# Joined value products and plain fp32 first projections in the first attention; the last head's values moved, high halves from PSUM

## The chip, the cores and the metric

The program runs on all 8 cores of one Trainium2 chip. Each core computes 2 of the 16 sequences; nothing is exchanged. The metric is the device time of the slowest core, in microseconds (us), as the median of several runs.

## The reference, cut to what matters

```python
# first layer: 2 sequences a core, x and u: (128, 256), 16 heads of 64
h = concat(Wqkv0 @ x[:, :, :128] + Winj0 @ u[:, :, :128],
           Wqkv1 @ x[:, :, 128:] + Winj1 @ u[:, :, 128:])      # q, k, v: 1024 rows each
score = einsum('bndi,bndj->bnij', q + r_w_bias, k) * 0.125
attn = einsum('bnij,bndj->bndi', softmax(score), v)
x = normalise_over_rows(Wo @ attn + bo + x)
# then two cross attentions over u, 16 heads of 128, one extra key and value each
x = x + CrossAttention_i(LayerNorm_i(x), u, u)                   # i = 1, 2
x = x + gelu(LayerNorm(x) @ w_fc1 + b_fc1) @ w_fc2 + b_fc2
```

## The kernel before

Matrices with weights are multiplied in three rounded passes (`three_pass`, L151): each operand is split into a high half (rounded to fp32r) and a low half (the rest), and high x low, low x high and high x high add up in PSUM. Weights come as pieces of 128 x 1024, or as half-pieces of 512 columns for k and q of head pairs 0 and 1 (`HALVES`), into four raw buffers; SyncE issues them in the order of `PIECES` and waits until the piece four before has been split. ScalarE writes a piece's high half (L497); VectorE takes the first 448 columns of the low half (L710), GpSimd the others (L424). A job of TensorE is one projection out of a piece: `q0`, `k0` (a head pair), `v0` (half, chunk, sequence), `Q`, `K`, `V` of the cross attentions; jobs go to two PSUM banks in turn, the first five (`AHEAD`) to five banks.

The first attention has 16 units: unit s is head pair s // 2 of sequence s % 2. Each engine runs its own list in program order, and semaphores alone tie them together. In step s TensorE (from L1081) issues the scores of s (`scores0`, L980), one job, the transposes of unit s - 1 (L995), the value product of unit s - 2 (`weighted0`, L1010, plain fp32), other jobs, and in every second step the output product of the pair two before (`out_product0`). Scores of s wait until the exponentials of s - 1 are done. ScalarE (from L572) takes in each step the transposed copy of unit s - 2 (L537), in every second step the high half of a pair's values (`av_high`, L542), the evacuation of the step before's k and q jobs, a split, the four exponentials (L589), then evacuations of v jobs (L516). VectorE has the other transposed copy, the low half, the maxima (L816), low halves of q and k, a split, the reciprocals and half the division (L829); GpSimd the other half. `probsT` has two buffers, by sequence. Ahead of step 0 TensorE runs `WARM_UPS` matmuls on constants and then the five jobs of `AHEAD`, which wait for the splits, for x and for u.

Between the stages `BRIDGE` and `BETWEEN` list jobs that TensorE does while a normalisation runs. In each of the three layer norms the transposed rows come back from TensorE (L1027), VectorE and ScalarE write one half each: the scaled value `hT` (L767, L552), from it the rounded high half `hT_hi` (L770, L555) and then VectorE the low halves (L772, L777). Ahead of the last one and behind it TensorE runs `WARM_NORM` and `WARM_TRANSPOSED` matmuls on constants. A cross attention has 20 steps (`STEPS`): at step h TensorE turns head h - 3 (`head_turned`, L1046), scores head h - 1 (L1136), projects, adds the output product of head h - 5 and multiplies the values of head h - 3 (`head_values`, L1055); past step 16 the last heads' output products follow the values. The high and low halves of two heads alternate in the two halves of `av_hi` and `av_lo`, so that the high half of head h waits for the output product of head h - 2 (L641).

## Time and profile before

| | us |
|---|---|
| median of 3 runs (255.68 to 256.21) | 255.83 |
| the profiled execution, its time | 255.84 |
| its span on the slowest core, 7 (others 252.5 to 253.6) | 254.0 |
| TensorE, matmuls busy | 244.1 |
| ScalarE / VectorE / GpSimd busy | 189.5 / 175.7 / 107.7 |

A row of the timeline is one instruction or several alike: start, duration, engine, source line, operation, output<-inputs, shapes, count, and in brackets the idle time before it with what ended it. PE is TensorE, ACT ScalarE, DVE VectorE, POOL GpSimd, SPq SyncE's queue. A plain fp32 matmul stands as two records. Matmul records overlap, so the distance of their starts, not their duration, is what one costs.

### The profile page before, as it was taken

Reading aid. Unit: us, or ns where it says so; the run is one execution under the profiler, and the core shown is the slowest. Engines: PE = TensorE matmul, PEld = TensorE weight load, DVE = VectorE, ACT = ScalarE, POOL = GpSimd, SP = SyncE. Lnnn points to the kernel's source line nnn. Section 1 sums busy time; section 2 is a strip of 40 time slices with the busy share of each in tenths; the row PEclk is TensorE's granted clock in tenths of the full one; section 3 lists DMA queues with packets and bytes.
Section 4 is the critical chain, followed back from the end, with each engine's and each line's share of the span. In section 5 each row is a group of like instructions: output and inputs, shape, how many; then the busy total and the mean of one; then the engine's idle time right before and its main releaser. Section 6 shows DMA issues by size and latency. Waiting matters only on the chain.

```text
span 254.0 us, 5708 instructions; the slowest of 8 cores (252.5 to 254.0 us)
## 1 busy us (share of the span) xinstructions
PE 244.1 (96%) x1966; PEld 220.6 (87%) x1966; DVE 175.7 (69%) x385; ACT 189.5 (75%) x493; POOL 107.7 (42%) x114
## 2 busy tenths in 40 slices
PE   6499999999999999999999999999999999999895
PEld 6488877887787878788999999999999999998895
DVE  1367886869576987558766776976965699965631
ACT  4369986879586897574887878986678899965480
POOL 2275464343143545324474344652268365730100
PEclk9689999999999999999999999999999999999999
DMA  5897344632202224071385334374253457900001
GB/s 142 253 237 239 108 141 131 93 100 83 85 1 85 83 83 143 26 252 55 122 240 165 135 123 144 101 208 129 99 190 110 141 166 210 80 5 0 3 1 41
DMA packets 10076, 30.18 MB, mean 119 GB/s; under 512 B 1120, under 2 KB 2880, under 8 KB 10048
## 3 DMA queue, kind: packets, MB, share of 16 engines
q1 hardware_dynamic: 9616, 28.25, 38.3%
q10 hardware_dynamic: 432, 1.57, 2.5%
q8 instruction: 16, 0.26, 0.4%
q14 instruction: 12, 0.10, 0.2%
HBM read 29.54 MB, written 0.28 MB: 117 GB/s over the span
## 4 chain that ended last, share of the span: by engine, by line
PE 84%; DVE 6%; ACT 4%; DMA 3%; issue 2%; SPq 0%; POOL 0%; ACTq 0%
PE bank L153 18%; PE bank L155 15%; PE bank L154 15%; PE bank L1010 6%; PE bank L980 6%; PE bank L995 5%; PE bank L1055 5%; PE bank L1136 5%; PE bank L1046 3%; DMA u_raw<-in_u 3%; ACT v_sb L648 1%; PE bank L1182 1%; DVE short_lo L710 1%; PE bank L1188 1%; PE bank L1183 1%
## 5 line engine op out<-in xcount | busy, mean ns | idle before, releaser
L424 POOL TENSOR_TENSOR short_lo<-raw,short_hi 128x576 fp32r<-128x576 f32 (+2 forms) x34 | 45.0, 1325 | 49.2 <-ACT short_hi L497 46.8
L497 ACT ACTIVATE short_hi<-raw 128x1024 fp32r<-128x1024 f32 (+1 forms) x34 | 34.4, 1011 | 0.9 <-DMA raw<-in_w_halves 0.9
L447 POOL TENSOR_TENSOR v_sb<-v_sb,c_rsum 128x256 f32<-128x256 f32 x32 | 19.6, 611 | 31.8 <-DVE c_rsum L793 31.8
L710 DVE TENSOR_TENSOR short_lo<-raw,short_hi 128x448 fp32r<-128x448 f32 (+2 forms) x34 | 30.0, 882 | 3.9 <-ACT short_hi L497 3.9
L460 POOL TENSOR_TENSOR pB<-pB,rsumB 128x512 f32<-128x512 f32 x16 | 17.0, 1060 | 34.8 <-DVE pA L829 34.8
L648 ACT ACTIVATE v_sb<-bank,c_nmax 128x129 f32<-128x129 f32 x64 | 23.1, 367 | 8.7 <-DVE c_nmax L886 8.2
L424 POOL TENSOR_TENSOR long_lo<-raw,long_hi 128x384 fp32r<-128x384 f32 (+1 forms) x17 | 20.4, 1202 | 8.3 <-ACT long_hi L497 8.1
L589 ACT ACTIVATE pA<-bank,nmaxA 128x256 f32<-128x256 f32 x32 | 14.9, 472 | 9.4 <-DVE nmaxA L816 9.1
L153 PE MATMUL bank<-q0h,long_hi 128*128 128x256 f32 x64 | 20.6, 322 | 0.4 <-DVE v_sb L735 0.4
L883 DVE COPY v_sb<-bank 128x256 f32<-128x256 f32 x32 | 13.6, 425 | 10.0 <-PE bank L1046 8.9
L1136 PE MATMUL bank<-k_sb,v_sb 128*128 128x129 f32 x128 | 19.9, 277 | 0.2
L816 DVE TENSOR_REDUCE nmaxA<-bank 128x2 f32<-128x512 f32 x16 | 11.0, 688 | 13.0 <-PE bank L980 12.9
L153 PE MATMUL bank<-c_lo,short_hi 128*128 128x256 f32 x64 | 19.3, 302 | 0.1
L524 ACT ACTIVATE k_sb<-bank,small 128x256 f32<-128x256 f32 x32 | 13.5, 475 | 8.0 <-PE bank L155 7.7
L1055 PE MATMUL bank<-v_sb 128*128 128x128 f32 x128 | 19.4, 273 | 0.0
L642 ACT ACTIVATE av_hi<-bank,small 128x256 fp32r<-128x256 f32 x32 | 15.3, 478 | 5.3 <-PE bank L1055 5.3
L153 PE MATMUL bank<-short_lo,c_hi 128*128 128x256 f32 x64 | 18.4, 288 | 0.3 <-ACT k_sb L524 0.3
L153 PE MATMUL bank<-long_lo,av_hi 128*128 128x256 f32 x64 | 18.4, 288 | 0.2 <-DVE av_lo L785 0.2
L785 DVE SCALAR_TENSOR_TENSOR av_lo<-bank,small,av_hi 128x256 fp32r<-128x256 f32 x32 | 15.4, 480 | 4.0 <-ACT av_hi L642 3.4
L497 ACT ACTIVATE long_hi<-raw 128x1024 fp32r<-128x1024 f32 x17 | 18.1, 1062 | 0.0
L154 PE MATMUL bank<-c_hi,short_lo 128*128 128x256 f32 x64 | 18.0, 281 | 0.0
L154 PE MATMUL bank<-q0h,long_lo 128*128 128x256 f32 x64 | 18.0, 281 | 0.0
(162 smaller groups left out, 878.7 us busy)
## 6 DMA issues: line engine op xcount, KB each, us to landing
raw<-in_w SPq DMA_DIRECT2D x47, 512.0 KB, 4.0
raw<-in_w_halves SPq DMA_DIRECT2D x4, 256.0 KB, 5.8
v_sb<-shift_dram ACTq DMA_DIRECT2D x2, 512.0 KB, 5.5
u_raw<-in_out_biases SPq DMA_DIRECT2D x6, 128.0 KB, 9.0
shift<-shift_dram SPq DMA_DIRECT2D x1, 512.0 KB, 6.9
shift<-shift_dram ACTq DMA_DIRECT2D x1, 512.0 KB, 6.4
X<-in_x SPq DMA_DIRECT2D x1, 256.0 KB, 2.7
u_raw<-in_u SPq DMA_DIRECT2D x1, 256.0 KB, 6.6
```

Of the source, the lines that this page charges most:

```text
L153: pe.matmul(out, w_hi, m_lo, start=start, stop=False, skip_group_check=skip)
L154: pe.matmul(out, w_lo, m_hi, start=False, stop=False, skip_group_check=skip)
L155: return pe.matmul(out, w_hi, m_hi, start=False, stop=stop, skip_group_check=skip)
L424: pool.tensor_tensor(lo[:, cut], raw_of(piece)[:, cut], hi[:, cut].bitcast(F32), ALU.subtract).then_inc(split_lo_pool, 1)
L447: pool.tensor_tensor(cp[i][:, :, 0:P], cp[i][:, :, 0:P], factor, ALU.mult).then_inc(norm_done, 1)
L460: pool.tensor_tensor(probs[1][b][:], probs[1][b][:], factor, ALU.mult).then_inc(normB_done, 1)
L497: act.activation(hi[:, cut], raw_of(piece)[:, cut], ACT.Copy).then_inc(split_hi_act, 1)
L648: ins = act.activation(cp[u % 3][:, b, :], SB[u % 2][:, 256 * b:256 * b + P + 1], ACT.Exp, bias=c_nmax[:, u % 3, b:b + 1], accum_out=c_sum ...
L710: dve.tensor_tensor(lo[:, cut], raw_of(piece)[:, cut], hi[:, cut].bitcast(F32), ALU.subtract).then_inc(split_lo_dve, 1)
L785: dve.scalar_tensor_tensor(half_of(av_lo, u), weighted(u), param(ly, BIAS_V, h - 4, 1), half_of(av_hi, u).bitcast(F32), ALU.add, ALU.subtr ...
L1055: ins = pe.matmul(weighted(u)[:, P * b:P * b + P], v_sb[:, b, P * (h - 3):P * (h - 3) + P], cpT[u % 2][:, b, :], start=True, stop=True)
L1136: ins = pe.matmul(SB[u % 2][:, 256 * b:256 * b + P + 1], q_sb[u % 2][:, b, :], k_sb[:, h - 1, b, :], start=True, stop=True)
```

## The change

- The k and q jobs of pairs 0 and 1 are done ahead of step 0 (`project_direct`) as plain fp32 matmuls of the weights as loaded with x and u as loaded, from tiles of their own (`direct`, in a part of `v_sb` that is used later). They are no longer in the ring of pieces. All four half-pieces and then the first four whole pieces are issued by SyncE without a wait. Seven warm-up matmuls stand ahead of them, five more between the x half and the u half of the first job.
- The v jobs of half 0, chunk 0 move from ahead of step 0 into it; q of pair 1 leaves it. The splits of v pieces (0,0) and (0,1) have their whole low half on VectorE. The output weights' piece is split behind the exponentials of step 1 (`SPLIT_LATE`).
- Value products of both sequences of a pair are issued together right behind the scores of every second step; the output product of the pair moves one step later, behind the transposes. `probsT` has four buffers. ScalarE's and VectorE's halves of the pair's values move behind the split of their step.
- The context's load is issued at step 6 instead of at the start; the load of the output bias waits for the direct jobs too.
- In the layer norms the high half is computed from PSUM by the same operation as the full value, ahead of it. `WARM_TRANSPOSED` is 3 instead of 5.
- In the second cross attention the values of the last head are issued in step 17, ahead of the output product of head 13.

```diff
@@ -45,8 +45,11 @@
-SPLIT_AHEAD = HALVES[:3] + [("v0", 0, 0), ("v0", 0, 1)] + HALVES[3:]
-SPLIT_SELF = {0: [("qk", 2)], 1: [("wo0",)], 2: [("qk", 3)], 3: [("v0", 1, 0)], 4: [("qk", 4)], 6: [("qk", 5)],
+DIRECT = HALVES
+SPLIT_AHEAD = [("v0", 0, 0)]
+SPLIT_LATE = {1: [("wo0",)]}
+DVE_ALONE = [("v0", 0, 0), ("v0", 0, 1)]
+SPLIT_SELF = {0: [("v0", 0, 1)], 1: [("qk", 2)], 2: [("qk", 3)], 3: [("v0", 1, 0)], 4: [("qk", 4)], 6: [("qk", 5)],
@@ -64,26 +67,33 @@
-PIECES = SPLIT_AHEAD + in_steps(SPLIT_SELF, UNITS) + SPLIT_BRIDGE + in_steps(SPLIT_CROSS[0], STEPS) + SPLIT_BETWEEN
-PIECES += in_steps(SPLIT_CROSS[1], STEPS)
+RING = SPLIT_AHEAD + in_steps({s: SPLIT_SELF.get(s, []) + SPLIT_LATE.get(s, []) for s in range(UNITS)}, UNITS) + SPLIT_BRIDGE
+RING += in_steps(SPLIT_CROSS[0], STEPS) + SPLIT_BETWEEN + in_steps(SPLIT_CROSS[1], STEPS)
+PIECES = DIRECT + RING
...
-NUMBER = {piece: i for i, piece in enumerate(PIECES)}
+NUMBER = {piece: i for i, piece in enumerate(RING)}
...
-SHORT = [x for x in PIECES if x[0] not in HELD]
-LONG = [x for x in PIECES if x[0] in HELD]
+SHORT = [x for x in RING if x[0] not in HELD]
+LONG = [x for x in RING if x[0] in HELD]
...
-WARM_UPS, WARM_NORM, WARM_TRANSPOSED = 9, 9, 5
+WARM_UPS, WARM_LOAD, WARM_NORM, WARM_TRANSPOSED = 7, 5, 9, 3
...
+    if piece in DVE_ALONE:
+        return PIECE
...
+def pooled(count):
+    return sum(piece not in DVE_ALONE for piece in RING[:count])
@@ -93,15 +103,15 @@
-AHEAD = [("k0", 0), ("q0", 0), ("k0", 1), ("v0", 0, 0, 0), ("v0", 0, 0, 1)]
+AHEAD = [("k0", 0), ("q0", 0), ("k0", 1), ("q0", 1)]
...
-    if _b == 0 and _p + 1 < PAIRS:
+    if _b == 0 and 1 < _p + 1 < PAIRS:
...
-for _s, _v in ((0, (0, 1, 0)), (1, (0, 1, 1)), (4, (1, 0, 0)), (6, (1, 0, 1)), (8, (1, 1, 0)), (9, (1, 1, 1))):
+for _s, _v in ((0, (0, 0, 1)), (0, (0, 0, 0)), (1, (0, 1, 1)), (1, (0, 1, 0)), (4, (1, 0, 0)), (6, (1, 0, 1)), (8, (1, 1, 0)), (9, (1, 1, 1))):
@@ -184,7 +194,7 @@
-        probsT = [[sb(f"pT{x}{i}", [P, 2, L]) for i in range(2)] for x in "AB"]
+        probsT = [[sb(f"pT{x}{i}", [P, 2, L]) for i in range(4)] for x in "AB"]
@@ -209,6 +219,8 @@
+        direct = [v_sb[:, 1, 512 * i:512 * i + 512] for i in range(len(DIRECT))]
@@ -230,6 +242,7 @@
+        direct_in = [sem(f"direct_in{i}") for i in range(len(DIRECT))]
@@ -300,12 +313,12 @@
-            if LO_DVE < PIECE:
-                eng.wait_ge(split_lo_pool, NUMBER[piece] + 1)
+            if piece not in DVE_ALONE:
+                eng.wait_ge(split_lo_pool, pooled(NUMBER[piece] + 1))
...
-            return (PJ + TB + [AVB])[n] if n < len(AHEAD) else PJ[n % 2]
+            return (PJ + TB)[n] if n < len(AHEAD) else PJ[n % 2]
@@ -348,6 +361,10 @@
+        def load_direct(eng, i):
+            eng.dma_start(direct[i], d["w_halves"][i]).then_inc(direct_in[i], 16)
@@ -357,13 +374,12 @@
-                for i in range(loaded, min(loaded + count, len(PIECES))):
+                for i in range(loaded, min(loaded + count, len(RING))):
...
-                        if LO_DVE < PIECE:
-                            sp.wait_ge(split_lo_pool, i - RAW_SLOTS + 1)
-                    src = d["w_halves"][HALVES.index(PIECES[i])] if PIECES[i] in HALVES else d["w"][WHOLE.index(PIECES[i])]
-                    sp.dma_start(raw[i % RAW_SLOTS][:, 0:columns(PIECES[i])], src).then_inc(raw_in[i % RAW_SLOTS], 16)
+                        wait(sp, split_lo_pool, pooled(i - RAW_SLOTS + 1))
+                    src = d["w_halves"][HALVES.index(RING[i])] if RING[i] in HALVES else d["w"][WHOLE.index(RING[i])]
+                    sp.dma_start(raw[i % RAW_SLOTS][:, 0:columns(RING[i])], src).then_inc(raw_in[i % RAW_SLOTS], 16)
@@ -372,20 +388,20 @@
+                    sp.wait_ge(proj_done, len(AHEAD))
...
-            load(1)
+            load_direct(sp, 0)
...
-            load(1)
+            load_direct(sp, 1)
...
-            load(len(SPLIT_AHEAD) - 2)
-            load(1)
+            load_direct(sp, 2)
+            load_direct(sp, 3)
+            load(RAW_SLOTS)
...
-            sp.dma_start(c_raw[:], d["ctxT"]).then_inc(ctx_in, 16)
-            load(2)
@@ -396,9 +412,10 @@
+                    sp.dma_start(c_raw[:], d["ctxT"]).then_inc(ctx_in, 16)
...
-            load(len(PIECES))
+            load(len(RING))
@@ -413,7 +430,7 @@
-                if LO_DVE == PIECE:
+                if piece in DVE_ALONE:
@@ -458,6 +475,8 @@
+                for piece in SPLIT_LATE.get(s, []):
+                    split(piece)
@@ -533,8 +552,8 @@
-                wait(act, av0_done, u - 1)
-                act.activation(flat(probsT[1][u % 2][:]), TB[1][:], ACT.Copy).then_inc(ptB_ready, 1)
+                wait(act, av0_done, u - 3)
+                act.activation(flat(probsT[1][u % 4][:]), TB[1][:], ACT.Copy).then_inc(ptB_ready, 1)
@@ -549,37 +568,35 @@
-                act.activation(hT[:, 1, :], TB[0][:, 0:256], ACT.Identity, bias=ln[:, 4 * n + 3:4 * n + 4],
-                               scale=ln[:, 4 * n + 1:4 * n + 2]).then_inc(hT1_ready, 1)
-                act.wait_ge(hT1_ready, n + 1)
-                act.activation(hT_hi[:, 1], hT[:, 1, :], ACT.Copy).then_inc(hT1_hi_ready, 1)
+                for half, ready in ((hT_hi[:, 1], hT1_hi_ready), (hT[:, 1, :], hT1_ready)):
+                    act.activation(half, TB[0][:, 0:256], ACT.Identity, bias=ln[:, 4 * n + 3:4 * n + 4],
+                                   scale=ln[:, 4 * n + 1:4 * n + 2]).then_inc(ready, 1)
...
-            split(SPLIT_AHEAD[0])
...
-            split(SPLIT_AHEAD[1])
+            evac(AHEAD[0])
...
-            for i, job in enumerate(AHEAD):
-                if i + 2 < len(SPLIT_AHEAD):
-                    split(SPLIT_AHEAD[i + 2])
-                evac(job)
+            evac(AHEAD[1])
+            split(SPLIT_AHEAD[0])
+            evac(AHEAD[2])
+            evac(AHEAD[3])
...
-                if b == 0 and p >= 2:
-                    av_high(p - 2)
...
+                if b == 0 and p >= 2:
+                    av_high(p - 2)
@@ -589,6 +606,8 @@
+                for piece in SPLIT_LATE.get(s, []):
+                    split(piece)
@@ -741,8 +760,8 @@
-                wait(dve, av0_done, u - 1)
-                dve.tensor_copy(flat(probsT[0][u % 2][:]), TB[0][:]).then_inc(ptA_ready, 1)
+                wait(dve, av0_done, u - 3)
+                dve.tensor_copy(flat(probsT[0][u % 4][:]), TB[0][:]).then_inc(ptA_ready, 1)
@@ -764,16 +783,17 @@
-                dve.tensor_scalar(hT[:, 0, :], AUX[:, 0:256], ln[:, 4 * n:4 * n + 1], ln[:, 4 * n + 2:4 * n + 3], ALU.mult,
-                                  ALU.add).then_inc(hT0_ready, 1)
+                for half, ready in ((hT_hi[:, 0], hT0_hi_ready), (hT[:, 0, :], hT0_ready)):
+                    dve.tensor_scalar(half, AUX[:, 0:256], ln[:, 4 * n:4 * n + 1], ln[:, 4 * n + 2:4 * n + 3], ALU.mult,
+                                      ALU.add).then_inc(ready, 1)
...
-                dve.tensor_copy(hT_hi[:, 0], hT[:, 0, :]).then_inc(hT0_hi_ready, 1)
...
+                dve.wait_ge(hT1_ready, n + 1)
@@ -795,22 +815,19 @@
-            split(SPLIT_AHEAD[0])
...
-            split(SPLIT_AHEAD[1])
+            evac(AHEAD[0])
...
-            for i, job in enumerate(AHEAD):
-                if i + 2 < len(SPLIT_AHEAD):
-                    split(SPLIT_AHEAD[i + 2])
-                evac(job)
+            evac(AHEAD[1])
+            split(SPLIT_AHEAD[0])
+            evac(AHEAD[2])
+            evac(AHEAD[3])
...
-                if b == 0 and p >= 2:
-                    av_low(p - 2)
@@ -820,6 +837,8 @@
+                if b == 0 and p >= 2:
+                    av_low(p - 2)
@@ -831,6 +850,8 @@
+                for piece in SPLIT_LATE.get(s, []):
+                    split(piece)
@@ -921,6 +942,23 @@
+            def project_direct(job):
+                n, piece = JOB[job], piece_of(job)
+                bank, w = bank_of(n), direct[DIRECT.index(piece)]
+                pe.wait_ge(direct_in[DIRECT.index(piece)], 16)
+                for src, moving in enumerate((X, u_raw)):
+                    if n == 0:
+                        pe.wait_ge((x_in, u_in)[src], 16)
+                    for c in range(2):
+                        cut = slice(256 * c + P * src, 256 * c + P * src + P)
+                        ins = pe.matmul(bank[:, 256 * c:256 * c + 256], w[:, cut], moving[:, :, P * c:P * c + P],
+                                        start=src == 0 and c == 0, stop=src == 1, skip_group_check=True)
+                    if n == 0 and src == 0:
+                        keep_warm(WARM_LOAD)
+                ins.then_inc(proj_done, 1)
@@ -933,14 +971,13 @@
-                            if n == 0 and c == 0:
-                                pe.wait_ge(zu_lo, src + 1)
...
+                    if job == V0_ORDER[0]:
+                        pe.wait_ge(zu_lo, 2)
@@ -989,7 +1026,7 @@
-                        pe.wait_ge(v0_ready, 1)
+                        pe.wait_ge(q0_ready, 2)
@@ -1008,7 +1045,7 @@
-                                        probsT[x][b][:, jt, :], start=(jt == 0), stop=(jt == 1))
+                                        probsT[x][u % 4][:, jt, :], start=(jt == 0), stop=(jt == 1))
@@ -1076,21 +1113,25 @@
-                project(job)
+                project_direct(job)
...
+                if b == 0 and p >= 2:
+                    weighted0(s - 4)
+                    weighted0(s - 3)
...
-                if p >= 1:
+                if b == 1 and p >= 2:
+                    out_product0(p - 2)
+                if s == UNITS - 1:
+                    weighted0(s - 3)
...
-                if b == 0 and p >= 2:
-                    out_product0(p - 2)
@@ -1143,7 +1184,10 @@
-                    head_values(ly, h)
+                    if ly < LAYERS - 1 or h < H + 2:
+                        head_values(ly, h)
+                    if ly == LAYERS - 1 and h == H + 1:
+                        head_values(ly, h + 1)
```

## Rows read from the trace of the kernel before

**Rows 1.** the first line of the page.

```profile
span 254.0 us, 5708 instructions; the slowest of 8 cores (252.5 to 254.0 us)
```

**Rows 2.** TensorE's waits, 0 to 40 us: engine, line, releaser: us, times, longest.

```profile
PE bank L153 <- DVE u_lo L800: 3.3, 1, 3.3
```

**Rows 3.** stretches: start and end, then length, busy us per engine, granted clock, DMA.

```profile
9.70:14.60 4.90, 4.82 (x22) 4.82 (x23) 2.75 (x5) 2.47 (x4) 2.67 (x3) 0.50 0.78 204
...
18.80:109.70 90.90, 90.90 (x737) 72.46 (x737) 69.56 (x152) 72.48 (x197) 40.18 (x35) 1.00 0.34 102
```

**Rows 4.** timeline of TensorE and ScalarE, the start.

```profile
1.17 3.86 PE L1034 MATMUL bank<-mean_w,ones 128*128 128x128 f32 x18 [1.17 <-POOL ones L412]
...
8.37 0.63 ACT L564 ACTIVATE u_hi<-u_raw 128x512 fp32r<-128x512 f32 x1 [3.64 <-DMA u_raw<-in_u]
9.36 0.63 ACT L497 ACTIVATE short_hi<-raw 128x512 fp32r<-128x512 f32 x1 [0.36 <-DMA raw<-in_w_halves]
...
12.60 1.05 ACT L497 ACTIVATE short_hi<-raw 128x1024 fp32r<-128x1024 f32 x1
```

**Rows 5.** timeline of TensorE, first scores of units 0 and 4.

```profile
18.85 0.38 PE L980 MATMUL bank<-k0l,q0h 64*128 64x256 f32 x2
...
36.44 0.39 PE L980 MATMUL bank<-k0l,q0h 64*128 64x256 f32 x2
```

**Rows 6.** timeline of TensorE, step 10.

```profile
71.42 0.39 PE L980 MATMUL bank<-k0l,q0h 64*128 64x256 f32 x2
...
72.12 0.28 PE L980 MATMUL bank<-k0h,q0h 64*128 64x256 f32 x2
72.33 0.39 PE L153 MATMUL bank<-z_lo,short_hi 128*128 128x256 f32 x1
...
73.87 0.60 PE L995 MATMUL bank<-small,pA 128*128 128x128 f32 x4
...
74.83 0.43 PE L1010 MATMUL bank<-pTA,v_sb 128*64 128x256 f32 x1
...
75.10 0.38 PE L1010 MATMUL bank<-pTA,v_sb 128*64 128x256 f32 x1
...
75.32 0.38 PE L1010 MATMUL bank<-pTA,v_sb 128*64 128x256 f32 x1
...
75.85 0.50 PE L153 MATMUL bank<-av_lo,long_hi 128*128 128x512 f32 x1
```

**Rows 7.** timeline of VectorE and ScalarE, unit 0.

```profile
19.85 0.69 DVE L816 TENSOR_REDUCE nmaxA<-bank 128x2 f32<-128x512 f32 x1 [1.34 <-PE bank L980]
...
20.58 0.48 ACT L589 ACTIVATE pA<-bank,nmaxA 128x256 f32<-128x256 f32 x1
...
22.39 0.61 ACT L516 ACTIVATE v_sb<-bank 128x512 f32<-128x512 f32 x1
```

**Rows 8.** timeline of VectorE and GpSimd, the second layer norm.

```profile
181.22 0.54 DVE L767 TENSOR_SCALAR pTB<-bank,small 128x256 f32<-128x256 f32 x1
181.79 1.29 DVE L770 CAST q0h<-pTB 128x256 fp32r<-128x256 f32 x1
...
183.46 0.62 DVE L710 TENSOR_TENSOR short_lo<-raw,short_hi 128x448 fp32r<-128x448 f32 x1
...
181.50 1.44 POOL L424 TENSOR_TENSOR short_lo<-raw,short_hi 128x576 fp32r<-128x576 f32 x1 [6.17 <-ACT short_hi L497]
```

**Rows 9.** timeline of TensorE and VectorE, last heads and last norm.

```profile
231.79 0.36 PE L153 MATMUL bank<-long_lo,av_hi 128*128 128x256 f32 x1
...
234.28 0.39 PE L153 MATMUL bank<-long_lo,av_hi 128*128 128x256 f32 x1 [0.18 <-DVE av_lo L785]
...
239.67 0.36 PE L1182 MATMUL bank<-q0h,short_hi 128*128 128x256 f32 x1
...
231.63 0.42 DVE L883 COPY v_sb<-bank 128x256 f32<-128x256 f32 x1 [0.47 <-PE bank L1046]
...
239.23 0.29 DVE L770 CAST q0h<-pTB 128x256 fp32r<-128x256 f32 x1
```

## The prediction, made before the change was run

> **What bounds the kernel now.** Five views, in this order. The page gives the span: 254.0 us on core 7, with 255.84 us as this execution's time, 0.01 us from the median of 255.83, so a change of the span is a change of the time [rows 1]. TensorE's waits name one long one in the first 40 us: 3.3 us for the low half of u [rows 2]. The stretches say what follows: from 9.7 to 14.6 us TensorE is granted half its clock (1.2 GHz), and from 18.8 to 109.7 us it is busy for all of 90.90 us at full clock [rows 3]. The timeline of ScalarE shows why the start is late: u's rounding starts at 8.37 us, released by its transfer; the second half-piece is in at 9.3, the first whole piece at about 12.6 [rows 4]. The scores of unit 0 start at 18.85 us and those of unit 4 at 36.44 [rows 5]; with no idle time between, the first attention is one unbroken TensorE stream once it runs. So three things count: when the first scores start, how long the stream is, and whether another engine breaks it.
>
> **The start.** Today each k/q job is 12 rounded matmuls at about 0.12 us (one job from 72.33 to 73.87, 1.54 us, [rows 6]); the new one is 4 plain fp32 matmuls, each recorded as two. No such job is in the trace; the nearest row is the plain fp32 value product, whose pairs of records start 0.22 us apart for 256 columns (75.10 to 75.32), which makes 8 x 0.216 = 1.73 us a job at 2.4 GHz and twice that at 1.2 GHz. I take 1.73 (ends 1.4 and 3.5). Each costs 0.2 us more than now, but waits for no rounding or low half.
> On core 7 the nine warm-ups are 18 records in 3.86 us from 1.17 on [rows 4], so seven end near 4.3 us; the z half of job 0 and five more warm-ups fill TensorE to about 6.4; u is in at 8.35 (order of transfers up to there unchanged); u half 0.9, then three jobs of 1.73, the second half-piece being in at 9.34: 8.35 + 0.9 + 5.2 = 14.5 us, against 18.85. The first scores start 4.3 us sooner. TensorE's idle time shrinks from 3.3 to about 2 us, and on cores where the first half-piece lands later there is hardly any, so I take full clock from there.
> But the two value jobs that stood ahead of the scores now stand behind them, and one rounding engine chain feeds both. The whole piece v(0,0) queues behind 0.25 MB more, so it lands near 13.1 us. ScalarE 1.05 us (14.15); VectorE now takes all 1024 columns of the low half: 448 take 0.62 us [rows 8], at the same rate 1.2 (15.4). The last two k/q low halves follow to 16.6, and only then the row maxima of unit 0. From the start of a unit's maxima to the end of ScalarE's four exponentials it takes 22.39 - 19.85 = 2.55 us [rows 7]. Scores 1, which wait for them, start at 19.2, though TensorE is through with both value jobs at 18.4: 0.8 us of wait.
> From here ScalarE is what is late. In step 1 it has a split (1.0), exponentials (1.8), the late output piece (1.0) and then value evacuations (0.6, overlapped 0.5 each): the k job of pair 2 needs the first of them and waits 0.6 us. Steps 2 and 3 lose their value products and last 3.4 us on TensorE, while ScalarE has 3.8 in each (transposed copy 0.5, evacuation 0.5, split 1.0, exponentials 1.8): 0.3 and 0.6 us of waits. Scores 4 start at 33.5 instead of 36.44 us: of 4.3 us gained 2.9 stay. On cores that rise to full clock later, first scores come at about 15.9 and, the chain being ScalarE's, scores 4 near 34.0. I take 33.8: gain 2.6.
>
> **The stream from step 4.** Work moved in: the value products of units 0 and 1, 2 x 4 pairs x 0.216 = +1.7 us. Work saved: changes of shape. A score block, with 64-row operands, lasts 0.91 us for 6 pairs; its last pair starts at 72.12 and the projection 0.21 later, against about 0.12 inside such a block. A value block takes 1.02 us for 4 pairs of 0.22, so about 0.15 of it is switching; the projection behind the scores takes 1.54 for 12 matmuls of 0.12, about 0.1 of it switching [rows 6]. Two value blocks side by side, right behind the scores, drop one switch into the block, one out of it and one between scores and projection each two steps, and with the output product behind the transposes one more; but transposes in front of scores are new. I count 0.3 us for each of six pairs of steps, 0.5 where two value jobs follow: -1.9 (ends 0 and -2.3; no block of 16 is in the trace).
> The new wait: ScalarE's high half of a finished pair waits for value products issued in its own step, with the exponentials of that step queued behind it. Step starts at t: value products end at t+2.85, high half to 3.4, exponentials to 5.25, next scores want them at t + 0.91 + 1.87 + 1.52 + 0.87 = 5.2. Steps 4, 6 and 8 have a value job more (1.4 us of cover), steps 10, 12, 14 none: 3 x 0.1, and +0.35 in all with the maxima behind VectorE's later low half (ends 0 and 2). Sum of the stage: +1.7 - 1.9 + 0.35 = +0.2. The context load moves behind step 6 (about 42 us), needed at step 11; the wait for four projections ahead of the bias load is long over; both nothing. Four transposed buffers for two: nothing but room.
>
> **The normalisations.** The high half comes from PSUM and the full value after it. First one: VectorE's second op reads PSUM too and costs what the full value does now, 0.54, rather than the 0.29 of the rounding copy [rows 8, 9], overlapped 0.1, and the next value evacuation releases the first query job: +0.1. Second one: the rounding copy took 1.29 us there, from 181.79 to 183.08, under GpSimd's split of 181.50 to 182.94 [rows 8]; that copy is gone, the low half starts as GpSimd ends, the split behind it 0.3 sooner, and the job waiting for that split gains 0.2. The Trainium skill (SBUF: State Buffer, section on who interferes with whom) says that the port pair of VectorE and GpSimd is an exclusive lock, taken by copies and by operations with two SBUF inputs; the row agrees. By that rule the new low half, with two SBUF inputs, would be held until GpSimd is done as well, so the gain is no more than the 0.2 to 0.3 already counted.
> Third one: five to three warm-ups (4 records, at half of the cold 0.214 of [rows 4] 0.43) and the high half 0.3 sooner than today's, which ends at 239.52 [rows 9]: the first chunk moves from 239.67 to 239.24, the low half is in by 240.1 and wanted at 240.3, and all behind it is TensorE's own work: -0.43.
>
> **The last head.** Today the product of head 13 starts at 231.79 and that of head 15 at 234.28, with the values of 15 between [rows 9]. Moved ahead, the values of 15 wait for their transposed copy (231.63 + 0.42 = 232.05), so TensorE stands 0.3 us and the product of 13 starts at 232.5, ends 233.5. The high half of 15 overwrites that of 13 and waits for its product: high half 233.5 to 234.0, low half (0.48) to 234.5, last product 234.55. A swap that looks free costs +0.28.
>
> **Sum.** -2.6 + 0.2 + 0.1 - 0.2 - 0.43 + 0.28 = -2.65 us: 255.83 - 2.65 = 253.2 us.
>
> **Rivals.**
> Low clock at the start, 255.0 us. TensorE still idles about 2 us on core 7, and before it was granted 1.2 GHz until 14.6 us after idling 3.3 [rows 2, 3]. If that returns from 8 to 14.6 us, 15 of the 28 records run at 0.43, the first scores start at 17.6, scores 4 at 35.6, and 0.8 us is left. For: the slowest of eight cores counts. Against: the warm-ups in between.
> Pairs return nothing, 255.1 us. Switching costs may sit in the weight loads and not in the order: then 0 for -1.9, the rest standing. For: no block of 16 is in the trace. Against: inside a value block no pair costs more than 0.22, so the rest of its 1.02 us is at its ends.
> Slower, 256.9 us: the early transfers share. Four whole pieces (2 MB) are now issued by 6 us where one was; if they take turns with the half-pieces, v(0,0) lands not at 13.1 but near 18, ScalarE and VectorE pass it on 5 us later, scores 4 start at 37.5 and the time is 1.1 us over. It decides from a landing at about 17 on, where scores 4 are back at 36.5. Against: today's transfers land in the order of issue [rows 4]. The Trainium skill (DMA: Bandwidth & Descriptors, section Queues, rings and completion order) says that each engine takes the descriptors of a ring in order; by that the rival fails.
>
> **How the numbers follow.** My forecast 0.63 (own range 252.2 to 254.3), low clock 0.14, pairs nothing 0.14, sharing 0.09. About 0.2% (0.5 us) is what a measurement of this kernel can tell from no change. Faster takes the first and nearly all of the next two, which sit 0.7 to 0.8 under: 0.85; within 0.07, mostly out of their tails and the rival's start; slower 0.08. The range runs from 251.8 (the shape changes at their end, no waits) to 255.2, which holds the two middle cases.
>
> **What would show it.** Right: plain matmuls 0.216 apart at full clock, first scores before 16 us, scores 4 at 33.5 to 34, value blocks of 16 records in 1.9 us, the last product of head 15 later against that of head 13 than now. Wrong: half clock after 9 us; v(0,0) landing after 14; TensorE waits over 0.3 us in steps 10 to 14, which would make ScalarE's order the bound.

## The result: faster by 0.4 to 0.8 %, where 1.0 % was forecast

The median of the changed kernel's 20 runs is 271.58 us (253.86 to 273.37) beside 255.88 us of the kernel before on the same chip; in 11 of the 20 two or four of its cores were granted 0.89 of the clock on average and took 271 to 273 us, so the comparison, here and below, rests on the other runs of each kernel. Their ratio to the kernel before is 0.9956, with a 95 % interval of 0.9941 to 0.9972 (written [0.9941, 0.9972] from here on), which is 1.1 us of 255.9. The profiled execution took 254.37 us, with a span of 252.5 us, 1.5 us under [rows 1]. Run again on another chip later, the changed kernel gave 0.9924 [0.9898, 0.9949], 1.9 us. The forecast was 2.65 us.

The spans by core:

```profile
core 2: 250.5 us, clock 0.999
...
core 4: 252.5 us, clock 1.000
...
core 6: 251.8 us, clock 1.000
core 7: 251.0 us, clock 0.999
```

Before, core 7 was the slowest and the cores lay within 1.5 us. Now core 7 is in the middle, core 4 is the slowest, and they lie within 2.0. The mean of the eight spans fell by 1.7 us (253.1 to 251.4), the slowest by 1.5. Core 4 by stretches, cut at the first scores of units 0, 1 and 4 and at the first matmul of the normalisation (columns as in [rows 3]):

```profile
16.00:20.49 4.49, 3.92 (x25) 2.97 (x25) 4.30 (x9) 3.71 (x11) 0.00 (x0) 1.00 0.43 144
20.49:34.98 14.49, 13.35 (x108) 11.53 (x109) 11.97 (x25) 13.54 (x37) 9.62 (x8) 1.00 0.46 148
34.98:108.45 73.47, 73.10 (x604) 59.35 (x605) 56.25 (x124) 56.67 (x153) 30.52 (x26) 1.00 0.30 91
108.45:252.50 144.05, 139.17 (x1162) 135.22 (x1160) 99.07 (x222) 107.20 (x283) 59.90 (x67) 1.00 0.44 118
```

From the scores of unit 4 to the end it is 217.52 us, where the kernel before took 217.60 (254.04 - 36.44 [rows 5]). The forecast for this part was a change of -0.05. All that is missing is missing ahead of the scores of unit 4: they start at 34.98 us, not at 33.8. The start of TensorE's timeline, core 4 and then core 7:

```profile
1.17 3.36 PE L1071 MATMUL bank<-mean_w,ones 128*128 128x128 f32 x14 [1.17 <-POOL ones L429]
5.40 2.07 PE L955 MATMUL bank<-X,v_sb 128*128 128x256 f32 x4 [0.87 <-DMA v_sb<-in_w_halves]
7.26 2.15 PE L1071 MATMUL bank<-mean_w,ones 128*128 128x128 f32 x10
9.25 1.03 PE L955 MATMUL bank<-u_raw,v_sb 128*128 128x256 f32 x4
...
12.35 1.13 PE L955 MATMUL bank<-X,v_sb 128*128 128x256 f32 x4 [0.34 <-DMA v_sb<-in_w_halves]
...
16.00 0.39 PE L1017 MATMUL bank<-k0l,q0h 64*128 64x256 f32 x2
...
20.49 0.39 PE L1017 MATMUL bank<-k0l,q0h 64*128 64x256 f32 x2 [0.57 <-ACT pB L606]
```

```profile
1.17 3.36 PE L1071 MATMUL bank<-mean_w,ones 128*128 128x128 f32 x14 [1.17 <-POOL ones L429]
4.32 1.34 PE L955 MATMUL bank<-X,v_sb 128*128 128x256 f32 x4
5.50 1.28 PE L1071 MATMUL bank<-mean_w,ones 128*128 128x128 f32 x10
8.40 1.13 PE L955 MATMUL bank<-u_raw,v_sb 128*128 128x256 f32 x4 [1.62 <-DMA u_raw<-in_u]
9.37 1.03 PE L955 MATMUL bank<-X,v_sb 128*128 128x256 f32 x4
```

Compare the first rows of the two. On core 4 the first half-piece lands at 5.4, after the seven warm-ups have ended at 4.53. Its four records take 2.07 us and the ten warm-up records 2.15; on core 7, where nothing is waited for, the same take 1.34 and 1.28. The slower pace is read as the half clock: the same four records take 1.03 us from 9.25 on, half as long, and in [rows 3] 22 records take 4.90 us where 0.50 was granted, 0.22 each against 0.12 at full clock. (The granted clock itself has no entry yet at this point of core 4.) Full pace comes at 9.25. u is in at 7.8 on core 4, but its half waits behind the slow warm-ups until 9.25. On core 7 it starts at 8.40, when u lands, and everything is at full pace. But the late clock is not what sets core 4's first scores: its third half-piece lands only at 12.30, the third job waits 0.34 us for it (row of 12.35), and 3.65 us later, at 16.00, the scores start. By these rows full clock from the start would not have brought them sooner. Core 6 is the one where the clock alone counts, as its half-pieces are in time:

```profile
5.37 2.07 PE L955 MATMUL bank<-X,v_sb 128*128 128x256 f32 x4 [0.84 <-DMA v_sb<-in_w_halves]
...
9.34 1.03 PE L955 MATMUL bank<-u_raw,v_sb 128*128 128x256 f32 x4
...
15.48 0.38 PE L1017 MATMUL bank<-k0l,q0h 64*128 64x256 f32 x2
```

ScalarE on core 4:

```profile
14.21 1.06 ACT L516 ACTIVATE short_hi<-raw 128x1024 fp32r<-128x1024 f32 x1 [1.42 <-DMA raw<-in_w]
15.18 0.58 ACT L532 ACTIVATE k0h<-bank 128x512 fp32r<-128x512 f32 x1
16.11 0.69 ACT L530 ACTIVATE q0h<-bank,small 128x512 fp32r<-128x512 f32 x1 [0.35 <-PE bank L955]
...
18.42 0.47 ACT L606 ACTIVATE pA<-bank,nmaxA 128x256 f32<-128x256 f32 x1 [0.68 <-DVE nmaxA L833]
```

v(0,0) lands at 14.2; the eight landings are 11.7 to 14.2, mean 12.9. Before, the first whole piece landed at 10.5 to 12.3, mean 11.6. Over the eight cores the scores of unit 1 start at the later of two times, to 0.1 us: the landing of v(0,0) plus 6.3, and the scores of unit 0 plus 4.3. On six cores it is the landing (13.5 and 19.80 on core 1), on core 6 the scores (15.48 and 19.77), on core 4 the landing (14.2 and 20.49), with the scores 0.2 us behind it (16.00 and 20.3). The same rule holds to 0.1 us on the 88 cores of the eleven profiled executions that keep this order (all but e1_hold, the kernels with the swap and those of the chip with 0.81 below).

A value block of step 4, and the end of the last cross attention with the third norm (TensorE, then ScalarE and VectorE):

```profile
34.98 0.39 PE L1017 MATMUL bank<-k0l,q0h 64*128 64x256 f32 x2 [0.40 <-ACT pB L606]
...
35.89 0.43 PE L1047 MATMUL bank<-pTA,v_sb 128*64 128x256 f32 x1
...
37.46 0.38 PE L1047 MATMUL bank<-pTB,v_sb 128*64 128x256 f32 x1
37.77 0.50 PE L163 MATMUL bank<-short_lo,z_hi 128*128 128x512 f32 x1
...
229.60 0.44 PE L1083 MATMUL bank<-small,v_sb 128*128 128x128 f32 x2
229.87 1.39 PE L1092 MATMUL bank<-v_sb 128*128 128x128 f32 x8
231.02 0.36 PE L163 MATMUL bank<-long_lo,av_hi 128*128 128x256 f32 x1
...
233.12 0.39 PE L163 MATMUL bank<-long_lo,av_hi 128*128 128x256 f32 x1 [0.44 <-DVE av_lo L805]
...
233.94 2.17 PE L1071 MATMUL bank<-mean_w,ones 128*128 128x128 f32 x18
...
238.18 0.36 PE L1226 MATMUL bank<-q0h,short_hi 128*128 128x256 f32 x1
...
232.08 0.48 ACT L661 ACTIVATE av_hi<-bank,small 128x256 fp32r<-128x256 f32 x1 [1.08 <-PE bank L165]
...
237.49 0.55 DVE L787 TENSOR_SCALAR q0h<-bank,small 128x256 fp32r<-128x256 f32 x1 [0.42 <-PE bank L1064]
```

The block of 16 records lasts 1.88 us (35.89 to 37.77), against 1.02 for one of eight [rows 6]. At the end the values of the last two heads stand together (1.39 us), the product of head 13 follows, ScalarE's high half of head 15 starts at 232.08 when that product is read, and the product of head 15 waits 0.44 for the low half.

### The profile page after: what moved, and what is told of

Same layout as the page of the kernel before. It is cut to its first block, busy times and chain, and to the rows that moved or that the text cites. A ratio compares the mean times of both kernels' runs of the same rounds, so it can differ in the third digit from the quotient of the medians.

```text
span 252.5 us, 5656 instructions; the slowest of 8 cores (250.5 to 252.5 us)
## 1 busy us (share of the span) xinstructions
PE 243.2 (96%) x1952; PEld 220.7 (87%) x1952; DVE 175.1 (69%) x381; ACT 186.7 (74%) x489; POOL 100.6 (40%) x108
## 4 chain that ended last, share of the span: by engine, by line
PE 74%; ACT 9%; DVE 8%; DMA 4%; issue 3%; SPq 1%; POOL 0%; DVEq 0%; ACTq 0%
PE bank L163 15%; PE bank L165 13%; PE bank L164 13%; PE bank L1047 6%; PE bank L1177 5%; PE bank L1092 5%; PE bank L1017 5%; PE bank L1032 4%; DMA raw<-in_w 4%; PE bank L1083 3%; DVE short_lo L729 2%; ACT pB L606 1%; ACT pA L606 1%; ACT short_hi L516 1%; ACT v_sb L667 1%
## 5 line engine op out<-in xcount | busy, mean ns | idle before, releaser
L441 POOL TENSOR_TENSOR short_lo<-raw,short_hi 128x576 fp32r<-128x576 f32 (+1 forms) x28 | 37.5, 1339 | 33.3 <-ACT short_hi L516 32.9
L516 ACT ACTIVATE short_hi<-raw 128x1024 fp32r<-128x1024 f32 x30 | 31.9, 1064 | 1.4 <-DMA raw<-in_w 1.4
L904 DVE COPY v_sb<-bank 128x256 f32<-128x256 f32 x32 | 13.6, 425 | 9.9 <-PE bank L1083 9.0
L1177 PE MATMUL bank<-k_sb,v_sb 128*128 128x129 f32 x128 | 19.9, 277 | 0.2
L661 ACT ACTIVATE av_hi<-bank,small 128x256 fp32r<-128x256 f32 x32 | 15.2, 476 | 5.8 <-PE bank L1092 4.7
L543 ACT ACTIVATE k_sb<-bank,small 128x256 f32<-128x256 f32 x32 | 13.4, 474 | 7.7 <-PE bank L165 7.4
L165 PE MATMUL bank<-c_hi,short_hi 128*128 128x256 f32 x64 | 18.0, 281 | 0.0
```

The lines of the kernel that those rows point to most:

```text
L165: return pe.matmul(out, w_hi, m_hi, start=False, stop=stop, skip_group_check=skip)
L441: pool.tensor_tensor(lo[:, cut], raw_of(piece)[:, cut], hi[:, cut].bitcast(F32), ALU.subtract).then_inc(split_lo_pool, 1)
L516: act.activation(hi[:, cut], raw_of(piece)[:, cut], ACT.Copy).then_inc(split_hi_act, 1)
L1177: ins = pe.matmul(SB[u % 2][:, 256 * b:256 * b + P + 1], q_sb[u % 2][:, b, :], k_sb[:, h - 1, b, :], start=True, stop=True)
```

## The experiments

**The early transfers.** e1_hold: SyncE waits for v(0,0) to land before it issues the next three whole pieces.

```diff
-            load(RAW_SLOTS)
+            load(1)
+            sp.wait_ge(raw_in[0], 16)
+            load(RAW_SLOTS - 1)
```

> The changed kernel, but SyncE waits for the landing of piece v(0,0) before it issues the next three whole pieces. Theory A (the first attention starts when v(0,0) has landed and been split: scores of unit 1 come 6.3 us after that landing on seven of eight cores, scores of unit 4 14.5 us later; where the later pieces take turns with it, it lands late): without them in flight v(0,0) lands at 11 to 12.5 us on all cores instead of 11.7 to 14.2, scores 4 of the slowest core move from 35.0 to about 34, the span from 252.5 to about 251.5. Rival B (transfers are taken in order of issue and the spread is the memory's own): landings stay spread over 11.7 to 14.2 us and the span stays at 252.5; if v(0,1) then comes too late, scores 4 are later, by up to 1 us.

Ratio 1.0003 [0.9974, 1.0032]: the gain is gone. v(0,0) landed at 11.5 to 12.4, mean 11.8. With the three pieces behind it the mean of the eight cores was 12.9 in the changed kernel and 12.4 to 12.9, 12.6 in the mean, in the fifteen profiled executions (the changed kernel's own among them) that issue their early transfers alike, so 0.8 us is the better figure. But on core 2 (timeline of ScalarE):

```profile
12.40 1.06 ACT L518 ACTIVATE short_hi<-raw 128x1024 fp32r<-128x1024 f32 x1 [0.91 <-DMA raw<-in_w]
...
17.16 1.06 ACT L518 ACTIVATE short_hi<-raw 128x1024 fp32r<-128x1024 f32 x1 [2.17 <-DMA raw<-in_w]
18.13 0.45 ACT L608 ACTIVATE pA<-bank,nmaxA 128x256 f32<-128x256 f32 x1
```

The split of v(0,1) stands ahead of the exponentials on ScalarE and now waits 2.17 us for its transfer; the scores of unit 1 wait 2.1 us for those exponentials. So pieces issued behind v(0,0) do delay it, but only by 0.8 us, and v(0,1) is needed as early. That takes back what was gained and no more: in the profiled execution the scores of unit 1 start at 19.25 in the mean of the cores (19.39 in the changed kernel), and the slowest core takes 252.7 us (252.5). The rest of the loss is in the other executions. In eight of the ten, one to three cores had a mean clock of 0.987 to 0.993, and in seven of them the slowest core was one of these; in the changed kernel that was so in two of nine. A mean of 0.993 is what core 5 shows in e5_dummy below, where one stretch at half clock cost 1.7 us. The profiled execution has no such core, so what brings it on is not shown; TensorE idles 1.6 to 2.1 us ahead of the scores of unit 1 on four of its cores, where the changed kernel has 0.9 at most.

e5_dummy puts 0.25 MB more ahead of v(0,0).

```diff
+            sp.dma_start(v_sb[:, 0, 1024:1536], d["w_halves"][0]).then_inc(extra_in, 16)
             load(RAW_SLOTS)
```

> The changed kernel with one more load of 0.25 MB, of no use, issued ahead of v(0,0). Theory A (the landing of v(0,0) sets the start on most cores): it lands 0.7 to 1.0 us later, and scores 1, scores 4 and the end follow by the same amount. Rival B (TensorE's own four jobs set the start): scores 1 and all behind stay.

Landings of v(0,0) 12.7 to 14.6, mean 13.4 (0.9 later than the 12.6 above), scores of unit 1 0.5 us later in the mean (19.9 against 19.4), and the rule "landing + 6.3" held wherever it was the later. One execution, 257.16 us; but its slowest core, 5, was late for something else. Its stream from the scores of unit 4 to the norm took 76.98 us, 3.5 more than the other cores', with this in it (TensorE; then a stretch):

```profile
53.29 0.28 PE L164 MATMUL bank<-u_hi,short_lo 128*128 128x256 f32 x1 [1.80 <-issue]
```

```profile
55.00:58.40 3.40, 3.40 (x19) 3.40 (x18) 3.40 (x9) 2.28 (x9) 1.61 (x2) 0.50 0.08 11
```

TensorE idles 1.8 us on nothing that the profile shows, and then runs 3.4 us of work at half clock, which is 1.7 us more. Whether the edit had a part in it one execution can't tell; the other seven spans were 251.2 to 253.0 us.

f3_hold_two issues two pieces, then waits.

```diff
+            load(2)
+            sp.wait_ge(raw_in[0], 16)
+            load(RAW_SLOTS - 2)
```

> The changed kernel, but SyncE issues the whole pieces v(0,0) and v(0,1) and waits for the landing of the first before it issues the other two. If all later transfers share with v(0,0) in the same measure, one beside it costs a third of what three cost: landing of v(0,0) mean 12.2 (12.86 with three, 11.85 with none), v(0,1) not later than 15.5, scores 1 at 18.6 to 19.3, time 254.3. If it is the piece right behind it that shares: landing as with three, 12.8, and the time as the changed kernel's or more, 254.7 to 255.

v(0,0) landed at 12.4 in the mean, v(0,1) at 13.6. On the same chip the kernels that issue all four at once (f1_three_edits, f2_two_edits) had v(0,0) at 12.4 and 12.7, so no gain in its landing can be told; v(0,1) came sooner (14.1 and 14.5 there). Ratio 0.9931 [0.9904, 0.9958], not to be told from the changed kernel's. f4_three_edits_hold adds it to the three edits below.

> The three edits and this hold together. If v(0,0) lands 0.6 us sooner and v(0,1) no later than 15.5: scores 1 max(landing + 5.8, scores 0 + 4.3), mean 18.4, mean core near 250.1, time near 253.1. If the later v(0,1) holds ScalarE's exponentials as when all three were held: scores 1 as without the hold or later, time 253.4 or more.

Ratio 0.9879 [0.9847, 0.9911] on two comparable times, mean core 250.2 us: no better than the three edits alone. Holding transfers back gained nothing in any of the three.

**The order behind the landing.** e7_swap empties the bank of k of pair 1 ahead of the split of v(0,0), on ScalarE and VectorE.

```diff
             evac(AHEAD[1])
-            split(SPLIT_AHEAD[0])
             evac(AHEAD[2])
+            split(SPLIT_AHEAD[0])
```

> The changed kernel with k of pair 1 evacuated ahead of the split of v(0,0) on ScalarE and VectorE, not behind it. Theory A (where v(0,0) lands late, what lies behind its landing is a chain: split 1.06, low half 1.23, two low halves 1.3, maxima, exponentials, 6.3 us in all): one evacuation leaves the chain, so scores 1 come 5.7 us behind the landing on cores bound by it, and 4.3 us behind scores 0 on the others. Rival B (scores 1 hang on the transfers of later pieces or on TensorE): still 6.3.

All eight cores were granted 0.888 of the clock on average, from about 14 us on, so its one time (270.78) says nothing. Where the landing was late, the scores of unit 1 followed it by 5.7 and 5.8 us instead of 6.3 (cores 2 and 6). The runs f1 and f2 below settle it.

**The output piece.** e2_wo_late splits it in step 4 instead of behind the exponentials of step 1.

```diff
-SPLIT_LATE = {1: [("wo0",)]}
+SPLIT_LATE = {4: [("wo0",)]}
```

> The changed kernel, but the output weights' piece is split behind the exponentials of step 4, not of step 1. Theory A (ScalarE bounds steps 1 to 3 in the changed kernel): a split of 1.0 us leaves ScalarE's list of step 1, the 0.7 to 0.8 us wait of TensorE ahead of the k job of pair 2 goes, scores 4 come 14.5 - 0.7 = 13.8 us behind scores 1, the stage from scores 4 to the mean matmul stays at 73.45 us, and the time falls by 0.7 us. Rival B (the waits of steps 2 and 3 take the gain back, since they hang on the exponentials and not on that split): scores 4 still 14.4 or more behind scores 1, time unchanged.

From the scores of unit 1 to those of unit 4 it took 13.87 us instead of 14.50, from there to the norm 73.68 instead of 73.46: 0.42 us net, the same on every core to 0.1 us. Its two comparable times are 253.61 and 254.03.

**The warm-ups.** e6_no_warm_load leaves out the five inside the first job.

```diff
-WARM_UPS, WARM_LOAD, WARM_NORM, WARM_TRANSPOSED = 7, 5, 9, 3
+WARM_UPS, WARM_LOAD, WARM_NORM, WARM_TRANSPOSED = 7, 0, 9, 3
```

> The changed kernel without the five warm-up matmuls between the x half and the u half of the first job. Theory A (they keep the clock up on the cores that rise early, and delay the u half by 1 to 1.4 us on those that rise late): without them some cores are granted 1.2 GHz for 3.4 us or more between 7 and 12 us, and there scores 0 come 1.5 to 3 us later and scores 1 follow at 4.3 us behind; the slowest core's span rises from 252.9 to 253.5 or more. Rival B (they only delay): no low stretch after 7 us, scores 0 on late cores near 15 instead of 16, span of the slowest core unchanged or 0.3 us less.

254.84 and 254.34 us, like the changed kernel, and a slowest core of 253.0 us where 253.5 or more was expected. Two cores came to full clock only at 10.4 and 10.8 us, and a third, at full clock from 4.3, was granted half from 7.7 to 11.1. The first scores were at 15.0 to 15.6 us on these and at 16.70 on core 4: four cores of eight are late, where two were. So the five matmuls keep the clock up on some cores; that they save time these two comparable times don't show.

Over the 104 cores profiled in thirteen kernels with seven and five warm-ups, 21 started the first job at 5.0 us or later while still at half pace. Their first scores came at 15.2 to 17.3 us. Of the other 83, 82 were at 13.1 to 15.2, and one at 16.1: it had idled for 1.9 us ahead of the first job and was granted half clock from 7.4 to 10.8. A late first job alone does not do it: on 21 further cores it started at 5.0 us or later too, but at full pace, and their first scores came at 13.3 to 15.1. The longest gap is core 0 of e8_unpaired_all: first job at 6.18, first scores at 17.29. To see whether the gap is the cause, g1_warm11 closes it and g2_warm4 widens it.

```diff
-WARM_UPS, WARM_LOAD, WARM_NORM, WARM_TRANSPOSED = 7, 5, 9, 3
+WARM_UPS, WARM_LOAD, WARM_NORM, WARM_TRANSPOSED = 11, 3, 9, 3    # g1; g2: 4, 5
```

> The changed kernel with eleven warm-up matmuls instead of seven ahead of the first job and three instead of five inside it. If the gap between the warm-ups' end (4.53 us) and the landing of the first half-piece (up to 5.9 us) keeps the slowest cores at half clock until about 9.5 us: no core has its u half later than 8.9 us or its first scores later than about 15.1, the slowest core's span falls by 0.8 to 1.2 us to about 251.5, and the time to 253.7 or so. If half clock there has another cause, and the spread of the landings sets the slowest core: one or two cores still start their scores near 16, time as the changed kernel's 254.7.

> The changed kernel with four warm-up matmuls instead of seven ahead of the first job, so that nearly every core has a gap before it. If the gap is the cause: most cores run at half clock to 9 us or later and start their scores at 15.5 to 16.5, mean of the cores' spans up by 1 us to 252.5, time 255.3 or more. If it is not: the same share of late cores as before, time 254.7.

With eleven the first scores came at 13.7 to 14.7 us on all eight cores; with four at 14.7 to 16.5, seven of them over 15.0. Core 0 with four warm-ups:

```profile
1.17 2.08 PE L1071 MATMUL bank<-mean_w,ones 128*128 128x128 f32 x8 [1.17 <-POOL ones L429]
5.27 2.07 PE L955 MATMUL bank<-X,v_sb 128*128 128x256 f32 x4 [2.03 <-DMA v_sb<-in_w_halves]
7.14 2.34 PE L1071 MATMUL bank<-mean_w,ones 128*128 128x128 f32 x10
...
16.48 0.39 PE L1017 MATMUL bank<-k0l,q0h 64*128 64x256 f32 x2
```

The times (ratio 0.9926 [0.9896, 0.9956] and 0.9973 [0.9941, 1.0006]) can be set against each other, 1.2 us apart with intervals that just overlap, but not against the changed kernel's: on that chip most cores of each kernel profiled there were granted 0.81 for 5 to 15 us from 13 to 17 us on, and the kernel before took 257.8. On another chip both ran side by side:

> The changed kernel itself, beside the next two on one chip. First scores over 15.2 us on the cores whose first half-piece lands after 4.53 us while TensorE is still at half clock, and on no others; one to three such cores in the profiled execution.

> Eleven and three warm-ups instead of seven and five, on the same chip as the changed kernel. If the gap sets the slowest core: no first scores later than 15.1 us, ratio to the kernel before 0.002 to 0.005 lower than the changed kernel's, that is 0.5 to 1.2 us. If not: the two ratios within 0.002 of each other.

0.9924 [0.9898, 0.9949] and 0.9913 [0.9889, 0.9937]: the second case, no difference in time. One to three late cores were expected in the changed kernel's profile; there was none (first scores 13.7 to 15.0), and the slowest core of each was one where v(0,0) landed late: at 13.3 (scores of unit 1 at 19.61) in the one, at 14.3 (20.62) in the other. Eleven warm-ups take away one of two ways to be the slowest core and leave the other.

**The last head.** e3_old_tail puts its values back behind the product of head 13.

> The changed kernel with the last head's values back behind the output product of head 13. Theory A (the move costs TensorE a wait for the transposed copy and holds the high half of head 15 behind head 13's product): from the transposes of the second layer norm to the first warm-up of the third one 54.4 us instead of 54.71, all else as in the changed kernel, 0.28 us faster. Rival B (the move gains or is free): 54.7 or more.

From the norm to the end 143.65 us on the cores at full clock, instead of 144.04: -0.4. Its three times, 271.3 to 271.6 us, cannot be compared, as two or four cores were granted 0.89 in each. TensorE on core 2:

```profile
227.39 0.44 PE L1083 MATMUL bank<-small,v_sb 128*128 128x128 f32 x2
...
230.50 0.39 PE L163 MATMUL bank<-long_lo,av_hi 128*128 128x256 f32 x1 [0.17 <-DVE av_lo L805]
...
231.32 1.95 PE L1071 MATMUL bank<-mean_w,ones 128*128 128x128 f32 x16
```

227.39 to 231.32 is 3.93 us; in the changed kernel 229.60 to 233.94 is 4.34.

**The pairs.** e4_unpaired undoes the pairing on TensorE alone, e8_unpaired_all on ScalarE and VectorE as well.

```diff
                 if b == 0 and p >= 2:
-                    weighted0(s - 4)
-                    weighted0(s - 3)
...
+                if p >= 1:
+                    weighted0(s - 2)
```

> The changed kernel with value products one unit a step behind the transposes again and the output product in the even steps, as before; ScalarE's and VectorE's order of the new kernel stays. Theory A (the pairing saves about 1.9 us of switching, and the two value products taken out of steps 2 and 3 leave TensorE waiting for ScalarE there): the value products refill those waits (1.3 us), so scores 4 come only 0.8 to 1.0 us later against scores 1, and the stage from scores 4 to the mean matmul takes 73.27 us as before against 73.45: in sum 0.6 to 0.8 us slower. Rival B (pairing returns nothing): scores 1 to the mean matmul within 0.2 us of the changed kernel's 87.95.

261.46 us. TensorE's waits of core 2 in the stream, 35 to 108 us:

```profile
PE bank L1047 <- DVE av_lo L759: 2.9, 3, 1.3
PE bank L1047 <- ACT v_sb L535: 2.2, 3, 0.7
```

The next value product waits for the low half of the pair before, which in this mix stands behind a split: this measured a bad mix, not the pairing.

> The changed kernel with all of the pairing undone: value products one unit a step, output product in even steps, and ScalarE's and VectorE's halves of a pair's values back at the head of their step. In the run without the last part the steps from 4 on took 5.4 us longer, since the low half of a pair stood behind that step's split while the next value product waited for it. Theory A (pairing saves 1.9 us of switching from step 4 on, 0.4 of it lost again to waits of steps 10, 12 and 14): scores 4 to the mean matmul 73.27 us as in the kernel before, scores 1 to scores 4 13.65 as before against 14.5 plus the two value products refilling ScalarE's waits, that is 15.2 to 15.5: in sum 0.6 to 0.9 us slower than the changed kernel. Rival B (pairing returns nothing): scores 1 to the mean matmul 87.95 as in the changed kernel.

256.87 us. Core 1, from the scores of unit 1 to those of unit 4 and on to the norm:

```profile
19.30:34.96 15.66, 15.27 (x124) 12.45 (x124) 12.54 (x30) 13.95 (x37) 9.61 (x8) 1.00 0.42 137
34.96:108.20 73.24, 73.24 (x590) 57.63 (x589) 54.89 (x119) 56.01 (x152) 30.62 (x26) 1.00 0.32 96
```

88.9 us together, against 87.95 in the changed kernel: pairing is worth 1.0 us.

**Together.** f1_three_edits takes three of these edits: the swap, the output piece in step 4, the last head's values back. f2_two_edits leaves the swap out.

> The changed kernel with three of its edits set otherwise: the output piece split in step 4 instead of behind step 1, the last head's values back behind the product of head 13, and the bank of k of pair 1 emptied ahead of the split of v(0,0). If the pieces add up: scores 1 to the mean's matmul 0.42 us shorter than in the changed kernel, mean to end 143.65 instead of 144.04 us (-0.4), scores 1 up to 0.5 us sooner after the landing of v(0,0) (5.8 instead of 6.3): mean core near 250.4, slowest core near 251.7, time near 253.4, that is 1.3 us under the changed kernel's undisturbed 254.7 and 0.991 of the kernel before. Rival: the gains go where the slowest core is not, and the spread of the cores grows again: slowest core 252.5, time 254.2.

> As the former, but with the split of v(0,0) back ahead of the emptying. If that order is worth something, scores 1 follow the landing of v(0,0) by 6.3 us instead of 5.8 wherever the landing sets them, and the mean core is 0.2 to 0.5 us behind the former, near 250.8; the time 253.5 to 254.0. If it is worth nothing: same stretch from landing to scores 1, same time.

0.9854 [0.9830, 0.9878] and 0.9899 [0.9878, 0.9921], mean core 250.1 and 250.7 us, mean of the slowest cores 250.9 and 251.7. ScalarE and VectorE on core 6 of the first, v(0,0) having landed at 13.3:

```profile
12.83 0.60 ACT L532 ACTIVATE k0h<-bank 128x512 fp32r<-128x512 f32 x1 [0.97 <-PE bank L955]
13.37 1.06 ACT L516 ACTIVATE short_hi<-raw 128x1024 fp32r<-128x1024 f32 x1
...
16.98 0.47 ACT L606 ACTIVATE pA<-bank,nmaxA 128x256 f32<-128x256 f32 x1 [0.79 <-DVE nmaxA L833]
...
16.26 0.68 DVE L833 TENSOR_REDUCE nmaxA<-bank 128x2 f32<-128x512 f32 x1
```

The 0.60 that stood behind the split now fills ScalarE's wait ahead of it; exponentials follow the split by 3.6 us (13.37 to 16.98) instead of 4.2 (14.21 to 18.42 on core 4 above). Scores of unit 1 follow the landing by 5.7, or the first scores by 4.55, 0.3 more than before the swap. The three edits with eleven, then with ten warm-ups:

> The three edits (output piece split in step 4, the last head's values back, bank emptied ahead of the split) and eleven and three warm-ups together. If both add: slowest core about 250.5 us, time about 252.4. If the warm-ups give nothing: as the three edits alone, slowest core 251.4, time near 253 or more.

> The three edits with ten and three warm-ups. The three edits alone gave 0.9854 on another chip. If closing the gap adds: 0.982 to 0.984 where the chip keeps full clock; if it adds nothing or brings a lower clock on: 0.985 to 0.988.

0.9887 [0.9845, 0.9929] on the chip with the 0.81 stretches (1.0 us better than g1_warm11 beside it), 0.9905 [0.9872, 0.9938] on the other (h1_changed_again beside it 0.9924); on both chips the intervals overlap. On the second the mean core is 250.1 us against 251.1 for the changed kernel beside it, and the mean slowest 251.4 against 252.0. No late core in either. Taken together, the three edits gain 0.9 to 1.1 us on the mean core on each of three chips (on the first against f3_hold_two), and 0.7 to 1.5 on the slowest; the warm-ups add nothing that these runs can tell, and the 0.982 to 0.984 that was named for the case in which both add up was not reached (0.9905). The best of all is the three edits with the warm-ups as they were, 3.7 us under the kernel before on its chip, though on three comparable runs only.

## Why the forecast was wrong, step by step

**The step that failed is "scores 4 near 34.0. I take 33.8: gain 2.6".** The times worked out for core 7 came out: first scores 14.65 (forecast 14.5), scores of unit 1 19.02 (19.2), of unit 4 33.52 (33.5), in part because v(0,0) landed there 0.4 us sooner than forecast (12.7) while the chain behind it took 6.3 us and not 6.1. But it was that core's landings that were read, and the slowest core of eight is another one now. Two terms were mis-sized:

- v(0,0) was put "near 13.1" for all cores. It landed at 11.7 to 14.2, and with 6.3 + 14.5 us behind it each tenth there is a tenth at the end: a landing at 14.2 makes 35.0. In the kernel before the first value piece was spread too (10.5 to 12.3), but nothing was late for it: TensorE's one long wait was for u [rows 2]. The three pieces behind it are about 0.8 us of the landing (e1_hold). The third half-piece, whose landing the sum left out, spreads as well: 9.4 to 12.3, and 12.3 on core 4 is what put its first scores at 16.0.
- For a core that comes to full clock late, the first scores were put at 15.9, and they came at 15.5 (core 6; on core 4 the half-piece decided). But behind them the chain was taken to be ScalarE's and to lose nothing: 34.0. It is not: the last direct job ends when the first scores start, and its evacuation, VectorE's low half, the maxima and the exponentials follow it in a row, 4.3 us to the scores of unit 1 (15.48 to 19.77 on core 6). 15.9 + 4.3 + 14.5 = 34.7.

The landing alone makes 35.0 on core 4 and 34.3 on core 1, the clock alone 34.3 on core 6, where 33.8 was allowed. The slowest core's 35.0 is 1.2 us of the 1.55 missing (2.65 - 1.1), and it comes from landings: that of v(0,0), with the third half-piece's 0.2 us behind it. The other 0.4 is how much less the runs gained (1.1) than the profiled pair (1.5); in two of the nine the slowest core had a mean clock of 0.992 or 0.993, those of 254.98 and 255.99 us. Two of the signs of being wrong that were set down came up on core 4, half clock after 9 us and v(0,0) landing after 14. On the second chip the slowest scores of unit 4 came at 34.13 and 1.9 us were gained, so how much is lost depends on how the landings fall in an execution.

**The rival "low clock at the start" (255.0)** held its idea and not its mechanism. It feared that half clock would return after 8 us; in the traces TensorE mostly has not left it yet, because the first half-piece comes after the warm-ups have ended. g1_warm11 and g2_warm4 show that the gap is the cause of late first scores. That it costs time is less sure. In six of the thirteen executions with seven and five warm-ups (e2, e3 among its cores at full clock, e8, f1, f3, f4) the core with the longest span was one that started late at half pace, its scores of unit 1 set by its first scores. But between four and eleven warm-ups the times differ by 1.2 us with intervals that just overlap, and between seven and eleven no difference was measured. Seven for nine was counted as an edit that costs nothing, with u as its cover. On the cores with a late first half-piece that cover is gone.

**The rival "early transfers share" (256.9)** had its direction right: 0.8 us, where it needed 4. The Trainium skill (DMA: Bandwidth & Descriptors, section Queues, rings and completion order) was cited against it, since each engine takes the descriptors of a ring in order. That rule is about order, and the prediction read a time out of it, that nothing issued behind v(0,0) delays it. e1_hold had it land at 11.8 in the mean, against 12.4 to 12.9. The whole pieces did land in the order of issue, but a 16 KB row issued behind the fourth of them landed at 15.5 us on core 7, ahead of the third (15.7) and the fourth (17.0). What slows the piece (the engines, the memory, the other cores) these runs do not tell.

**The stream from step 4**: forecast +0.2, measured +0.19 (73.27 to 73.46). The blocks of 16 last 1.88 us, and steps 2 and 3 take the waits for ScalarE as forecast: 14.5 us from scores 1 to scores 4, 14.3 forecast. The shape changes cannot be read alone; unpaired, this part is 73.24 with 1.7 us fewer products in it (the 1.7 is the forecast's own count), so they and the waits make -1.5 together, as worked out (-1.9 + 0.35). The rival "pairs return nothing" is refuted by e8_unpaired_all: one execution, but all its eight cores agree to 0.05 us from the scores of unit 1 to the norm.

**The normalisations**: from the first one's transposed rows to the second's +0.09 in the mean of the cores (+0.1 forecast); third one -0.37 (-0.43), its first chunk starting 1.38 us after the transposes of the normed rows (236.80 to 238.18) instead of 1.71. Second one: from its transposed rows to the last warm-ups +0.06 in all, of which the last head is +0.40 (e3_old_tail), so -0.34 is left where -0.2 was forecast. No run takes a norm's edit back alone, so these are differences of stretches.

**The last head**: forecast +0.28, measured +0.40 (e3_old_tail). The wait named, high half behind the product of head 13, is in the rows (232.08), and the 0.44 us behind it. That the whole from step 4 on came to -0.08 where -0.05 was forecast is partly luck: the second norm saved 0.14 more and the last head lost 0.12 more.
